# Second gather table stored as two exact parts, one 512-column product per tile, in a ring of 8 groups

**Profile.** How to read it: one execution, slowest core, us unless ns; L and a number is a source line. 1 busy time by engine, 2 the same in 40 slices (tenths; PEclk the granted TensorE clock), 3 DMA queues, 4 the chain that set the end, 5 groups by cost and what they waited for, 6 DMA issues and landing times. The chain is left out here.

```text
span 2579.7 us, 38468 instructions
## 1 busy us (share of the span) xinstructions
PE 2153.3 (83%) x9532; PEld 1622.9 (63%) x9532; DVE 1070.7 (42%) x3122; ACT 639.0 (25%) x1391; POOL 1639.7 (64%) x1712
## 2 busy tenths in 40 slices
PE   5999978999999999998997778777777777776297
PEld 1878856666667666766765566655666656655075
DVE  1778913333333333333332444444444444444144
ACT  4545531211112211121212122222222222210054
POOL 0000037777777777777765777777777777775766
PEclk8999989999999999999998998899888889988598
DMA  9666444555555555555543444334334344342462
GB/s 236 239 212 257 193 161 148 174 180 181 172 170 170 183 174 170 170 171 169 188 160 125 116 120 116 116 116 117 116 115 119 116 117 117 117 119 85 155 198 81
DMA packets 159892, 397.28 MB, mean 154 GB/s; under 512 B 34926, under 2 KB 92241, under 8 KB 145932
## 3 DMA queue, kind: packets, MB, share of 16 engines
q0 software_dynamic: 81648, 219.65, 29.0%
q10 hardware_dynamic: 35772, 124.12, 12.6%
q1 hardware_dynamic: 42337, 51.93, 7.2%
HBM read 260.70 MB, written 138.94 MB: 155 GB/s over the span
## 5 line engine op out<-in xcount | busy, mean ns | idle before, releaser
L516 POOL DMA_INDIRECT gnn_ring<-table,g_idx x1564 | 1504.7, 962 | 702.9 <-issue 468.3
L559 PE MATMUL gnn_pagg<-gnn_ring,gnn_oh 128*128 x3904 | 1052.3, 416 | 293.1 <-PEq L50 248.2
L559 PEld LDWEIGHTS gnn_pagg<-gnn_ring,gnn_oh 128*128 128x128 f32 x3904 | 742.3, 202 | 563.5 <-issue 456.2
L543 DVE TENSOR_TENSOR gnn_oh<-gnn_col,g_dst 128x256 f32<-128x256 f32 x976 | 409.2, 427 | 1014.7 <-DVEq L50 1013.5
L801 ACT COPY second_wr<-gnn_pm 128x512 f32<-128x512 f32 x196 | 115.3, 588 | 761.2 <-PE gnn_pm L745 761.2
L1081 ACT ACTIVATE gnn_qe<-gnn_pq,gnn_bq 128x128 f32<-128x128 f32 x98 | 36.0, 368 | 710.2 <-PE gnn_pq L1049 710.2
L403 PE MATMUL pre_psum<-pre_whigh,pre_high 128*128 128x512 f32 x392 | 158.8, 405 | 13.1 <-DVE pre_low L310 8.6
L337 DVE SCALAR_TENSOR_TENSOR second_wr<-pre_bs,pre_cr,second_wr 128x512 f32<-128x512 f32 x232 | 159.3, 745 | 2.8
L745 PE MATMUL gnn_pm<-gnn_whigh,gnn_high 128*128 128x512 f32 x392 | 157.2, 401 | 0.8 <-ACT second_wr L801 0.8
L403 PE MATMUL pre_psum<-pre_whigh,pre_low 128*128 128x512 f32 x392 | 154.4, 394 | 0.0
L403 PE MATMUL pre_psum<-pre_wlow,pre_high 128*128 128x512 f32 x392 | 153.7, 392 | 0.0
(11 more groups left out here) (177 smaller groups left out, 2158.9 us busy)
## 6 DMA issues: line engine op xcount, KB each, us to landing
table<-pre_rows ACTq DMA_DIRECT2D x49, 1024.0 KB, 4.8
table<-second_wr ACTq DMA_DIRECT2D x48, 1024.0 KB
gnn_ring<-table,g_idx POOLq DMA_INDIRECT x1564, 2.8
bucket<-gnn_zrow SPq DMA_DIRECT2D x16, 650.0 KB, 4.5
g_xT<-bucket SPq DMA_DIRECT2D x20, 520.0 KB, 4.2
pre_bs<-in_L_gnn_bases SPq DMA_DIRECT2D x32, 240.0 KB, 7.3
pre_bs<-in_L_gnn_bases SPq DMA_DIRECT2D x30, 256.0 KB, 3.7
x1T<-gnn_x1T ACTq DMA_DIRECT2D x49, 128.0 KB, 4.5
```

What stands on the lines that cost most here:

```text
L516: eng.indirect_dma_start(self.ring[:, q % RG, t, 0:D], None, self.g.table[self.l][:, :], bass.IndirectOffsetOnAxis(ap=self.g.idx[:, at:at ...
L543: self.nc.vector.tensor_tensor(self.oh[:, h, :, :], self.col[:, :].unsqueeze(1).to_broadcast([P, n, P]), self.g.dst[:, ds(q * TPG + h * n, ...
L559: mm = nc.tensor.matmul(pagg[:, k, 0:self.width], self.oh[:, h, i, :], self.ring[:, ds(q & (RG - 1), 1), t, 0:self.width].rearrange("p o n ...
```

**Timings so far.**

| what | value |
|---|---|
| median of 3 runs | 2581.3 us (2579.49 to 2581.54) |
| the profiled execution | 2581.57 us, span 2579.7 us |
| busy PE / DVE / ACT / POOL | 2153.3 / 1070.7 / 639.0 / 1639.7 us |
| gathers of layer 0, from first to last | 357.4 to 1346.46 us |
| gathers of layer 1, from first to last | 1375.55 to 2367.37 us |
| gather, issue to landing (median) | 2.8 us |
| `multiply`, 128x512, mean of one (L745) | 391 ns |
| table copy from PSUM, 128x512, mean of one (L801) | 588 ns |
| one-hots of two tiles on DVE, 128x256, mean of one (L543) | 427 ns |
| HBM read / written | 260.70 / 138.94 MB |

**Reference program.**

```
xn = layernorm(x)                                 # 6250 nodes x 256, 100000 edges sorted by dst
# relational graph network, two layers (l = 0, 1), 8 relations
W = einsum('rb,bio->rio', coeffs[l], bases[l])
h = einsum('ni,rio->rno', x, W)                   # the table: 8 rows of 256 values for each node
msg = h[edge_type, src] * deg_inv[dst][:, None]   # the gather
agg = segment_sum(msg, dst, num_segments=6250)
x_new = agg + x @ self_loops[l]                   # relu after layer 0
# and beside it linear attention on xn
x = x + gnn(xn) + mix(xn)
x = x + ffn(layernorm(x))                         # each node goes to the best of 32 experts
```

**Change tried.** The table of layer 1 has rows of 512 values, a part rounded to float32r and the rest (product minus that part), 2 KB where it was 1 KB. ScalarE writes the first part; VectorE subtracts it from the product in PSUM. TensorE begins the next `multiply` after these subtractions. The table block is stored in four pieces, from one buffer of four pieces where there were two buffers of a whole block. In layer 1 one-hots and rows are float32r, a tile takes one product of 512 columns, the ring has 8 groups, and VectorE adds the two halves of the sums.

```diff
@@ -27,7 +27,8 @@
 NTP = NG * TPG
-RG = 16
+RG = (16, 8)
+REUSED = NG - min(RG)
 FREE = 1
@@ -98,7 +99,7 @@
         dram = lambda name, shape, dt: nc.dram_tensor(name, shape, dt).ap()
-        self.table = [dram(f"table{l}", (NP * R, D), F32) for l in range(2)]
+        self.table = [dram(f"table{l}", (NP * R, (1 + l) * D), F32) for l in range(2)]
         self.x1T = dram("x1T", (NP, D), F32)
@@ -479,15 +480,18 @@
         self.nc, self.g, self.l = nc, g, l
-        self.width = D + 1 if l == 0 else D
-        self.ring = s.sb("ring", [P, RG, TPG, ROW])
+        self.rg = RG[l]
+        self.row = D if l == 0 else 2 * D
+        self.width = D + 1 if l == 0 else 2 * D
+        self.ring = s.sb("ring", [P, self.rg, TPG, ROW if l == 0 else 2 * D])
         self.col = s.sb("col", [P, P])
-        self.oh = s.sb("oh", [P, HALF, TPG // HALF, P])
+        self.oh = s.sb("oh", [P, HALF, TPG // HALF, P], F32 if l == 0 else F32R)
+        self.tiles = self.ring if l == 0 else self.ring[:, :, :, :].bitcast(F32R)
         self.pagg = s.ps("pagg", [P, 1 + l, 512])
...
         self.groups_in, self.gate, self.ring_ok = sems["groups_in"], sems["gate"], sems["ring_ok"]
-        self.landed = [s.sem(f"landed{j}") for j in range(RG)]
+        self.landed = [s.sem(f"landed{j}") for j in range(self.rg)]
         self.agg_ok, self.agg_free = sems["agg_ok"], sems["agg_free"]
@@ -499,23 +503,25 @@
+        rg = self.rg
         for q in range(NG):
-            eng.wait_ge(self.landed[q % RG], 16 * sum(min(TPG, NT - p * TPG) for p in range(q % RG, q + 1, RG)))
+            eng.wait_ge(self.landed[q % rg], 16 * sum(min(TPG, NT - p * TPG) for p in range(q % rg, q + 1, rg)))
             eng.sem_inc(self.groups_in, 1)
...
     def gather(self, eng):
+        rg = self.rg
         for q in range(NG):
-            if q >= RG and q % FREE == 0:
-                last = eng.value_load(self.g.reuse[0:1, q + FREE - 1 - RG:q + FREE - RG], min_val=2, max_val=NG + NB)
+            if q >= rg and q % FREE == 0:
+                last = eng.value_load(self.g.reuse[0:1, q + FREE - 1 - rg:q + FREE - rg], min_val=2, max_val=NG + NB)
                 eng.wait_ge(self.pairs, last)
...
                 at = q * TPG + t
-                eng.indirect_dma_start(self.ring[:, q % RG, t, 0:D], None, self.g.table[self.l][:, :],
+                eng.indirect_dma_start(self.ring[:, q % rg, t, 0:self.row], None, self.g.table[self.l][:, :],
                                        bass.IndirectOffsetOnAxis(ap=self.g.idx[:, at:at + 1], axis=0)
-                                       ).then_inc(self.landed[q % RG], 16)
+                                       ).then_inc(self.landed[q % rg], 16)
@@ -523,7 +529,7 @@
         if self.l == 0:
-            for j in range(RG):
+            for j in range(self.rg):
                 ins = self.nc.vector.memset(self.ring[:, j, :, D:ROW], 1.0)
@@ -557,7 +563,7 @@
                     mm = nc.tensor.matmul(pagg[:, k, 0:self.width], self.oh[:, h, i, :],
-                                          self.ring[:, ds(q & (RG - 1), 1), t, 0:self.width].rearrange("p o n -> p (o n)"),
+                                          self.tiles[:, ds(q & (self.rg - 1), 1), t, 0:self.width].rearrange("p o n -> p (o n)"),
                                           start=False, stop=False, skip_group_check=True)
@@ -570,11 +576,12 @@
     NC = 4
+    EARLY = 2
     CW = R * D // NC
...
         agg = Aggregate(nc, s, g, 0)
-        rows = wr
+        rows = wr[:, :, :].rearrange("p a (n r i d) -> p (a n) r i d", n=NC // 2, r=R // NC, i=2)
         whigh = s.sb("whigh", [P, H2, R * D], F32R)
@@ -601,12 +608,12 @@
         xn_ok, xT_ps, high_ok, low_ok, split_ok = (s.sem(n) for n in ("xn_ok", "xT_ps", "high_ok", "low_ok", "split_ok"))
-        chunk_ok, half_ok, rows_ok = (s.sem(n) for n in ("chunk_ok", "half_ok", "rows_ok"))
+        chunk_ok, hi_ok, lo_ok = (s.sem(n) for n in ("chunk_ok", "hi_ok", "lo_ok"))
         p_ok, p_free, kt_ok, er_ok, kf_ok, kv_done = (s.sem(n) for n in (
...
         kept = [s.sem(f"kept{k}") for k in range(2)]
-        stored = [s.sem(f"stored{k}") for k in range(2)]
+        stored = [s.sem(f"stored{n}") for n in range(NC)]
         dve_own = g.dve_own
@@ -671,8 +678,16 @@
+            def rows_low(lo, hi):
+                for n in range(lo, hi):
+                    reach(eng, hi_ok)
+                    V.tensor_tensor(rows[:, n, :, 1, :].bitcast(F32R), pm[:, n, 0:CW].rearrange("p (r d) -> p r d", d=D),
+                                    rows[:, n, :, 0, :], ALU.subtract).then_inc(lo_ok, 1)
+
             def step(b, k, prev):
                 agg.onehots(eng, b, seq)
+                if b > 1:
+                    rows_low(EARLY, NC)
                 if prev:
@@ -680,6 +695,8 @@
                     low_part(k)
+                if prev:
+                    rows_low(0, EARLY if b < NB - 1 else NC)
@@ -700,6 +717,7 @@
             keys((NB - 1) % 2)
+            rows_low(0, NC)
             agg.end(eng)
@@ -737,7 +755,7 @@
                 if b:
-                    eng.wait_ge(rows_ok, b)
+                    eng.wait_ge(lo_ok, NC * b)
                 x, w = (high[:, k, :, :], low[:, k, :, :]), (whigh, wlow)
@@ -794,19 +812,18 @@
-            def store(b, k):
-                reach(eng, stored[k], 16)
+            def store(b):
                 for n in range(NC):
+                    reach(eng, stored[n], 16)
                     reach(eng, chunk_ok)
-                    ins = nc.scalar.copy(rows[:, k, n * CW:(n + 1) * CW], pm[:, n, 0:CW])
-                    if b == NB - 1 and n == NC // 2 - 1:
-                        ins.then_inc(half_ok, 1)
-                        reach(eng, half_ok)
-                        eng.dma_start(table_rows(g, 1, b)[:, 0:R * D // 2], rows[:, k, 0:R * D // 2]).then_inc(stored[k], 16)
-                ins.then_inc(rows_ok, 1)
-                reach(eng, rows_ok)
-                lo = R * D // 2 if b == NB - 1 else 0
-                eng.dma_start(table_rows(g, 1, b)[:, lo:], rows[:, k, lo:]).then_inc(stored[k], 16)
+                    nc.scalar.copy(rows[:, n, :, 0, :].bitcast(F32R),
+                                   pm[:, n, 0:CW].rearrange("p (r d) -> p r d", d=D)).then_inc(hi_ok, 1)
+
+            def send(b, lo, hi):
+                for n in range(lo, hi):
+                    reach(eng, lo_ok)
+                    eng.dma_start(table_rows(g, 1, b)[:, n * 2 * CW:(n + 1) * 2 * CW],
+                                  rows[:, n, :, :, :].rearrange("p r i d -> p (r i d)")).then_inc(stored[n], 16)
@@ -819,22 +836,29 @@
                     keep(b, k)
+                if b > 1:
+                    send(b - 2, EARLY, NC)
                 if prev:
-                    store(b - 1, 1 - k)
+                    store(b - 1)
                 reach(eng, kt_ok)
...
                 nc.scalar.activation(kr[:, k, :], kt[:, k, :], ACT.Relu).then_inc(er_ok, 1)
-
+                if prev:
+                    send(b - 1, 0, EARLY if b < NB - 1 else NC)
+
+            for n in range(NC):
+                eng.sem_inc(stored[n], 16)
             for k in range(2):
-                eng.sem_inc(stored[k], 16)
                 eng.sem_inc(kept[k], 16)
...
                 step(b, b % 2, b > 0)
-            store(NB - 1, (NB - 1) % 2)
+            store(NB - 1)
+            send(NB - 1, 0, NC)
+            for n in range(NC):
+                reach(eng, stored[n], 16)
             for k in range(2):
-                reach(eng, stored[k], 32 if k == (NB - 1) % 2 else 16)
                 reach(eng, kept[k], 16)
@@ -944,7 +969,10 @@
                     reach(eng, xb_in[j], 16)
-                    ins = V.tensor_tensor(xb[:, j, :], xb[:, j, :], bo[:, :], ALU.add)
+                    V.scalar_tensor_tensor(out=xb[:, j, :], in0=agg.pagg[:, j, 0:D], scalar=g.dinv[:, ds(n - 1, 1)],
+                                           in1=xb[:, j, :], op0=ALU.mult, op1=ALU.add)
+                    ins = V.scalar_tensor_tensor(out=xl[:, :], in0=agg.pagg[:, j, D:2 * D], scalar=g.dinv[:, ds(n - 1, 1)],
+                                                 in1=bo[:, :], op0=ALU.mult, op1=ALU.add)
                 if choice or ranked or attended or total:
@@ -954,15 +982,14 @@
                 if total:
-                    ins = V.scalar_tensor_tensor(out=xb[:, j, :], in0=agg.pagg[:, j, 0:D], scalar=g.dinv[:, ds(n - 1, 1)],
-                                                 in1=xb[:, j, :], op0=ALU.mult, op1=ALU.add)
+                    eng.sem_inc(agg.agg_free, 1)
+                    ins = V.tensor_tensor(xb[:, j, :], xb[:, j, :], xl[:, :], ALU.add)
                 if choice or ranked or attended or total:
...
                 if total:
-                    eng.sem_inc(agg.agg_free, 1)
                     x2 = r.x2[:, ds(n - 1, 1), 0:D].rearrange("p o d -> p (o d)")
...
                 if attended:
```

(11 more changed lines are left out.)

**Predicted.** The prediction took GpSimd's gathers to set the pace in both layers, unchanged by the edit. The turn between the layers at +6 and layer 1's end at -1 gave net +5 to +6: 2587 us, range 2579 to 2605.

**After the run.** Change in run time: +0.73%.

The changed kernel takes 2598.68 us (median of 8 runs, 2597.72 to 2602.08) against 2580.61 us (2576.55 to 2581.54): ratio 1.0073, 95% interval 1.0062 to 1.0084, 18 us slower. The profiled execution took 2601.19 us, with a span of 2599.5 us; the span before is 2579.7 us, so the two traces differ by 19.8 us.

The account below looks back on a forecast made before the run.

Parts of the forecast that it names:

- the turn: Between the layers: 1.4 us for subtractions, 4.1 for storing four pieces at the end, 0.5 for more issues; +6.
- a risk of the right size with the wrong cause: In layer 1: gathers of 2 KB issued only 2% slower would cost 20 us; slower overall was given 0.55.
- The other side: Around the blocks and at layer 1's end: relieved TensorE gives back idle time, 2574 us; faster by over 0.2% given 0.10.
- GpSimd sets the pace, TensorE's saving is off the path: Both layers: gathers set the pace; some 400 us less TensorE busy time in layer 1 does not shorten the path.
- DMA keeps up with 2 KB rows: Layer 1 gathers: doubled rows need about 210 GB/s, engines some 75% busy, and they keep up.
- A ring of 8 groups is enough: Layer 1: the ring holds 40 us of gathers and TensorE follows closely, so hardly a wait.
- The pace of the gathers does not change: Both layers: about 1.26 us a tile, 236 to 238 gathers in 300 us, whatever the load beside it.
- The subtractions in layer 0 are hidden: Layer 0: four VectorE subtractions a block, some 3 us in 20, hidden as VectorE is 106 of 300 us busy.
- The end of layer 1, -1: After the last gathers: last tiles summed about 2 us sooner, VectorE's extra operation takes 1 back; -1 us.
- VectorE's forecast +1: End of layer 1: VectorE's extra operation takes back 1 of the about 2 us gained on the last tiles.

**Why the direction was right and the size was not.**

The forecast was 2587 us in a range of 2579 to 2605, slower the likeliest; measured were 2598.7 us. The direction and the range hold; the added time was 18 us where 6 were forecast. The main cause of the 18 us is that GpSimd's gathers, which set the pace, took longer where VectorE's instructions ran as they began: 10.8 of the 19.8 us between the two traces. The direction had a sound reason, the turn, but most of the added time came from a step that was forecast at nothing. The range reached so high for a risk of the right size with the wrong cause, gathers slowed by rows of 2 KB: that it held is partly luck. The other side, idle time given back by a relieved TensorE for 2574 us, did not come.

**GpSimd sets the pace, TensorE's saving is off the path: right; its size was not.** Some 400 us of busy time were to go. The sums of layer 1 kept TensorE busy for 551 us before and 369 after, 182 less: its instructions overlap, so their mean of 416 ns is not what one adds (1052.3 us for 3904 of them is 270 ns each). TensorE's busy time in a 300 us window of layer 1 fell from 235 to 191 us, and GpSimd still issued 236 gathers in it. It fell by less than the instruction count (1066 to 776) as the granted clock there went from 0.88 to 0.76, that is, more of the time was spent at 1.2 and less at 2.4 GHz, with TensorE idle for longer. With each product done twice in the changed kernel, layer 1 took 996.1 us against 996.8: the saved work is worth nothing.

**DMA keeps up with 2 KB rows: right.** Forecast 75% busy, measured a share of 0.75 at 219 GB/s; the median from issue to landing in layer 1 went from 2.8 to 3.7 us. With 1 KB rows in the changed kernel layer 1 took 998.4 us against 996.8, so the bytes cost nothing.

**A ring of 8 groups is enough: right.** The kernel before, with that ring in layer 1 and nothing else changed, kept the gathers of its layers at 989.0 and 991.0 us (989.0 and 991.8 with 16 groups).

**The pace of the gathers does not change: this step failed, and it is the main cause.** It was read from counts in windows of 300 us, where one gather is 0.4%, as large as what was looked for. The gathers of the two layers took 5.8 and 5.0 us longer, 10.8 of the 19.8 us between the traces. A gather that begins while VectorE works on two operands in SBUF waits until that instruction is nearly done: up to 0.25 us behind one of 0.43 us, and 0.95 and 1.12 us in the two gathers that met a split of 128x2048 weights, in both kernels. Gathers that begin with nothing in flight take 0.948 us in both kernels. With the one-hots of VectorE left out of the changed kernel, and all its bytes kept, layer 0 took 983.2 and layer 1 984.3 us, and the kernel 2579.5 us, 19 us less. That is proof that VectorE holds up the gathers, not that all the added time is one-hots: in the trace before, gathers lost 14 us under them already, in that of the changed kernel 21. The Trainium skill, "SBUF — State Buffer", section "Who interferes with whom", states that a VectorE instruction with two SBUF inputs contends with a GpSimd instruction that reads SBUF, and one with at most one SBUF input, outside the two-port modes, does not. The trace agrees: 77 gathers of layer 0 began under a subtraction that reads one operand in PSUM and one in SBUF, and lost 0.1 us together.

**The subtractions in layer 0 are hidden: wrong, though not by their busy time.** They fit beside TensorE (0.69 us each) and hold up no gather themselves. But they push the instruction behind them, the attention keys with two SBUF operands, across the starts of gathers. It is a matter of 0.06 us: before the change 12 of the 13 that met a gather began at most 0.02 us before it and cost it nothing, after the change 15 of 16 began 0.06 to 0.13 us before it and cost it 0.16 to 0.23 us each, 3.3 us in all. With the subtractions left out and the stores still doubled the gathers that met it lost 0.1 us, and layer 0 took 989.3 us, as before the change, against 994.2 to 997.2 us with them. Of this difference 2.3 us are a median gather of 946 ns in that trace where the changed kernel's has 949; what the 782 gathers took beyond 782 median ones still fell, to 11.6 us from 14.6.

**The turn between the layers, +6: mechanism right, size too large.** Before the last `multiply` TensorE waited 1.55 us instead of 0.77, the 0.7 of a subtraction, as forecast. From the start of the last copy of the table to the first gather it is 7.8 us (1379.95 to 1387.77) instead of 4.3 (1371.26 to 1375.55): +3.5, where 0.7 for the last subtraction, 4.1 for the bytes and 0.5 for the issues were forecast. The last store is now issued 1.7 us after the start of that copy instead of 0.6, and as late with the subtractions left out, so the four issues cost 1.1 us and hide the subtraction. From there to the first gather it is 6.1 us instead of 3.7: the bytes cost 2.4 us, not 4.1. The sum that was forecast as +6 is thus +4.3. In these two traces GpSimd sees only +2.7 (29.1 to 31.8), as TensorE finished the sums of layer 0 8.6 us after the last gather instead of 10.3. Such differences come without a change: the kernel before with a ring of 8 in layer 1, in which this code is the same, had 8.9 us there and a turn of 27.6.

**The end of layer 1, -1: not there.** From the end of the last gather to the end of the last product it was 6.7 us before and 6.6 us after the change, where 2 us less were forecast. The last products, in the timeline of the changed kernel, beside four a moment earlier:

```profile
2382.35 1.18 PE L565 MATMUL gnn_pagg<-gnn_ring,gnn_oh 128*128 x4 [0.55 <-issue]
...
2386.87 2.07 PE L565 MATMUL gnn_pagg<-gnn_ring,gnn_oh 128*128 x4 [3.35 <-PEq L51]
```

After 3.35 us of waiting, four products took 2.07 us instead of 1.18: the granted clock was 0.50 in them, 1.2 GHz, and 1.00 in those before the wait. The last group also landed 0.5 us later after its gather. With these went the gain of fewer instructions. From the last gather to the first scatter it was 25.8 us instead of 24.5; other traces of nearly the same code had 24.1 to 25.8, so VectorE's forecast +1 can't be told from scatter.

**What stays open.** Every variant of the changed kernel that kept its one-hots had layer 1 at 995.0 to 998.4 us, and the kernel before had 991.8 and 991.0 us. Neither the bytes (998.4 us with 1 KB rows), nor TensorE's pace (996.1 with each product done twice), nor VectorE's added instructions (995.3 with its old end of a block), nor the last two together (995.0) account for it. That the loss lies in gathers that meet VectorE is shown; which shift of the timing makes it larger in layer 1 is not. Its size is uncertain by one or two us, as there is one trace of each kernel: beyond 782 gathers of the trace's median length, layer 1 took 11.6 and 13.3 us in the two traces of the kernel before and 14.9 to 20.7 us in those of the changed kernel that kept its one-hots. Of the rest, 3.7 us lie before the first gather, in code that is unchanged; its length was 357.4 and 360.0 us with the kernel before and 358.1 to 361.5 us with the changed ones, so most of it is scatter. Averaged over the two traces of the kernel before (16 and 8 groups) and the five of the changed kernel and its variants that left the code up to the turn as it is, the start differs by 1.4 us, layer 0 by 6.6, the turn by 3.7, layer 1 by 4.9 and the rest by 0.5: 17.1 us, near the 18 of the medians.

**What to carry to other kernels.**

Where GpSimd's issue of indirect DMAs is the bottleneck, VectorE is not off the path however idle it is: an instruction with two SBUF operands that is under way as a gather begins, and runs for more than 0.13 us after that, is paid by the gather. Look for it in the spread of the gathers' durations, not in counts per window, and ask of every instruction added to VectorE what stands behind it and where its operands lie. Work taken from an engine that only follows gives nothing back, here 976 instructions for 0 us, while what the new data format adds at a turn between stages, here 3.5 us of stores, has nothing to hide behind.

**What the runs showed of the hardware.**

- The wait depends on the phase. A one-hot of 0.43 us that began 0.1 us before the gather cost it 0.18 to 0.21 us, one that began 0.2 us before it 0.08 to 0.11 us: the gather loses what is left of the instruction beyond some 0.13 us after its own start. One that began with the gather or later cost it nothing. Then it is VectorE that waits: in the changed kernel one-hots that began from 0.04 us before to 0.03 us after the start of a gather took 0.43 to 0.50 us and all ended 0.46 us after it, as this one, which takes 0.48 us beside a gather of the usual length:

```profile
499.81 0.48 DVE L549 TENSOR_TENSOR gnn_oh<-gnn_col,g_dst 128x256 f32<-128x256 f32 x1 [0.44 <-DVEq L51]
499.83 0.95 POOL L522 DMA_INDIRECT gnn_ring<-table,g_idx  x1 [0.30 <-issue]
```

- Two operands in SBUF are not the only case. The pairing also finds waits under a subtraction of one scalar in SBUF (L1019, 128x256 f32, one tensor operand): 20 gathers, 118 ns each. The page of the Trainium skill named above, in the same section, counts that form among those that can take both ports, and the trace agrees.
- The gather itself has no fixed length: its median was 949 ns in five traces and 946 in four, and the scatters at the end of the kernel went with it (987 and 984 ns), while VectorE's and ScalarE's instructions differed by 1 or 2 ns. No run shows why.
- One-hots cost the kernel more through the gathers than the change did: without them the gathers of both layers were 24 us shorter, 19 of it what gathers no longer lost and 5 the shorter median gather.
